# The causal mask of the second chunk: an affine select on GpSimd in place of mask matmuls on TensorE

**Trace summary.** How to read it: one execution, slowest core, us unless ns; L and a number is a source line. 1 busy time by engine, 2 the same in 40 slices (tenths; PEclk the granted TensorE clock), 3 DMA queues, 4 the chain that set the end, 5 groups by cost and what they waited for, 6 DMA issues and landing times.

```text
span 472.7 us, 6312 instructions; the slowest of 8 cores (464.8 to 472.7 us)
## 1 busy us (share of the span) xinstructions
PE 409.8 (87%) x2177; PEld 188.9 (40%) x2177; DVE 294.1 (62%) x570; ACT 188.4 (40%) x368; POOL 139.6 (30%) x189
## 2 busy tenths in 40 slices
PE   1868999969788699999799999999987979999924
PEld 0333555534344133434334434443333544555401
DVE  3669688763766257674546655638574644576894
ACT  3343344457555355532542533434552032112223
POOL 2016557551244233132022032113121411131254
PEclk9997999979999799999899999999997999999966
DMA  8607523379965644223002002020102000000002
GB/s 226 196 22 198 143 74 61 103 131 223 134 150 96 136 112 145 67 90 88 25 0 69 0 24 67 1 78 13 44 3 89 0 1 0 1 1 1 0 0 89
DMA packets 33023, 34.29 MB, mean 73 GB/s; under 512 B 5344, under 2 KB 23776, under 8 KB 32992
## 3 DMA queue, kind: packets, MB, share of 16 engines
q1 hardware_dynamic: 32992, 33.90, 29.4%
HBM read 27.59 MB, written 6.29 MB: 72 GB/s over the span
## 4 chain that ended last, share of the span: by engine, by line
PE 59%; DVE 13%; issue 7%; ACT 6%; SPq 5%; DMA 4%; POOL 4%; POOLq 0%; ACTq 0%
PE bank L698 10%; PE bank L725 9%; PE bank L741 9%; PE bank L657 9%; PE bank L566 6%; PE bank L639 4%; SPq L480 4%; PE bank L687 3%; PE bank L577 3%; POOL shared L1488 2%; ACT attend_sb L878 2%; PE bank L749 1%; DMA shared<-in_ctx 1%; DMA attend_sb<-qk_scratch 1%; POOL head_fac L1442 1%
## 5 line engine op out<-in xcount | busy, mean ns | idle before, releaser
L878 ACT ACTIVATE attend_sb<-bank 128x512 f32<-128x512 f32 (+1 forms) x192 | 83.5, 492 | 119.3 <-PE bank L641 61.9
L657 PE MATMUL bank<-attend_sb,v_all 128*64 128x512 f32 (+3 forms) x384 | 85.3, 526 | 0.0
L639 PE MATMUL bank<-attend_sb 128*128 128x512 f16 (+1 forms) x192 | 53.8, 342 | 10.6 <-DMA attend_sb<-qk_scratch 9.8
L566 PE MATMUL bank<-shared 128*128 128x512 f16 x192 | 47.8, 411 | 3.0 <-DVE shared L1056 3.0
L1452 POOL TENSOR_TENSOR small<-small,eps 128x1 f32<-128x1 f32 x32 | 6.9, 216 | 120.7 <-DVE small L1196 120.6
L1442 POOL TENSOR_TENSOR head_fac<-head_var,half 128x4 f32<-128x4 f32 x16 | 17.7, 1109 | 74.1 <-DVE head_var L1155 74.0
L639 PEld LDWEIGHTS bank<-attend_sb 128*128 128x128 f16 x192 | 18.2, 99 | 42.6 <-ACT attend_sb L878 21.1
L725 PE MATMUL bank<-shared 128*128 128x512 f16 x144 | 32.1, 379 | 0.2 <-DVE shared L1188 0.2
L741 PE MATMUL bank<-shared 128*128 128x512 f16 x144 | 32.1, 379 | 0.0
L566 PEld LDWEIGHTS bank<-shared 128*128 128x128 f16 x192 | 19.8, 104 | 28.1 <-issue 6.1
L657 PEld LDWEIGHTS bank<-attend_sb,v_all 128*64 128x64 f32 x384 | 19.6, 138 | 26.1 <-issue 21.3
(11 more groups left out here) (190 smaller groups left out, 715.5 us busy)
## 6 DMA issues: line engine op xcount, KB each, us to landing
attend_sb<-qk_scratch SPq DMA_DIRECT2D x160, 64.0 KB, 2.6
shared<-in_ctx SPq DMA_DIRECT2D x16, 256.0 KB, 6.6
qk_scratch<-shared SPq DMA_DIRECT2D x16, 256.0 KB, 4.7
shared<-in_x SPq DMA_DIRECT2D x14, 256.0 KB, 3.8
shared<-in_L_xattn_W_t SPq DMA_DIRECT2D x4, 512.0 KB, 4.8
out<-shared SPq DMA_DIRECT2D x6, 256.0 KB, 2.1
attend_sb<-in_L_attn_Wq_t SPq DMA_DIRECT2D x2, 512.0 KB, 5.6
attend_sb<-in_L_attn_Wk_t SPq DMA_DIRECT2D x2, 512.0 KB, 9.0
```

The lines of the kernel that those rows point to most:

```text
L566: last = pe.matmul(dst, xnT[:, slot, a_, c], w_qkv[n][:, b_, c], start=(c == 0 and (a_, b_) == (0, 0)), stop=(c == KC - 1 and a_ == 1))
L639: last = pe.matmul(s_ps(n)[:, q0:CHUNK], key, qk[:, 0, m, q0:CHUNK], start=True, stop=not diagonal(p, j))
L657: last = pe.matmul(o_ps(p)[m * VD:(m + 1) * VD, q0:CHUNK], v_all[:, j, h * VD:(h + 1) * VD], probs_of(p, j, m), start=(j == 0), stop=(j == ...
L878: act.activation(probs_of(p, j, m), s_ps(n)[:, span(p, j):CHUNK], ACT.Exp, scale=MAP_SCALE).then_inc(expd, 1)
```

**Timings so far.**

| | before |
|---|---|
| time, median of 3 runs | 471.03 us (470.96 to 471.62) |
| the profiled execution: its time, its span | 474.54 us, 472.7 us |
| spans of the 8 cores | 464.8 to 472.7 us |
| TensorE matmuls busy | 409.8 us (87% of the span) |
| VectorE busy | 294.1 us (62%) |
| ScalarE busy | 188.4 us (40%) |
| GpSimd busy | 139.6 us (30%), 189 instructions |
| all mask matmuls (L641) | 128, of which 64 in the second chunk |

**Task.**

```
q = apply_rotary(rmsnorm(q), cos, sin); k = apply_rotary(rmsnorm(k), cos, sin)   # 16 maps of width 32
scores = jnp.einsum('bhqd,bhkd->bhqk', q, k)
causal = jnp.tril(jnp.ones((T, T), bool))
scores = jnp.where(causal[None, None], scores, -jnp.inf)
attn = jax.nn.softmax(scores.astype(jnp.float32), axis=-1)
attn = attn.reshape(B, H, 2, T, T)
attn = attn[:, :, 0] - lam * attn[:, :, 1]      # 8 heads of two maps each
out = jnp.einsum('bhqk,bhkd->bhqd', attn, v)
out = layernorm(out) * (1.0 - LAMBDA_INIT)
x = x + out @ Wproj.T
x = x + cross_attention_with_ffn(layernorm(x), context)
x = x + int8_product(layernorm(x), rhs)
```

**Modification.** In the second chunk (p >= 8) the score matmul of a diagonal tile closes its own accumulation, and the matmul that added -60000 to the future is left out. After the exponentials of both maps GpSimd zeroes the future in the ring buffer in place, with one affine select over both maps' first 128 columns. The value matmuls of such a tile wait for the select (`cleared`) instead of the exponentials (`expd`). The select is the first thing that GpSimd does in its slot. The first chunk keeps the mask matmuls.

```
+CLEAR_FROM = HEADS
...
@@ -407,6 +408,14 @@
 
         def diagonal(p, j):
             return j >= key_tiles(p) - CT
+
+        def cleared_by_pool(p, j):
+
+            return p >= CLEAR_FROM and diagonal(p, j)
+
+        def diagonals(p, j):
+
+            return CT * (p - CLEAR_FROM) + max(j + 1 - (key_tiles(p) - CT), 0)
 
         def probs_of(p, j, m):
             return prob[:, (keys_before(p) + j) % RING, m, 0:CHUNK - span(p, j)]
@@ -636,14 +645,18 @@
                 q0 = span(p, j)
                 block_ = 1 if j // CT == p // HEADS else 2
                 key = qk[:, block_, m, j % CT * P:(j % CT + 1) * P]
-                last = pe.matmul(s_ps(n)[:, q0:CHUNK], key, qk[:, 0, m, q0:CHUNK], start=True, stop=not diagonal(p, j))
-                if diagonal(p, j):
+                last = pe.matmul(s_ps(n)[:, q0:CHUNK], key, qk[:, 0, m, q0:CHUNK], start=True,
+                                 stop=cleared_by_pool(p, j) or not diagonal(p, j))
+                if diagonal(p, j) and not cleared_by_pool(p, j):
                     last = pe.matmul(s_ps(n)[:, q0:q0 + P], ident16[:, :], mask16[:, :], start=False, stop=True)
                 last.then_inc(scored, 1)
 
             def multiply(p, j):
                 h = p % HEADS
-                pe.wait_ge(expd, unit(p, j, 1) + 1)
+                if cleared_by_pool(p, j):
+                    pe.wait_ge(cleared, diagonals(p, j))
+                else:
+                    pe.wait_ge(expd, unit(p, j, 1) + 1)
                 if j == 0:
                     reached(pe, combined, p - 2 if p < HEADS else p - 1)
                     if p == 2:
@@ -1436,6 +1449,13 @@
                 reached(pool, qkT_ready, 2 * (t - 1))
                 pool.tensor_tensor(qkr[:, t % 2], cos_part, sin_part, ALU.add).then_inc(qkr_ready, 1)
 
+            def clear_future(p, j):
+
+                pool.wait_ge(expd, unit(p, j, 1) + 1)
+                ahead = prob[:, (keys_before(p) + j) % RING, :, 0:P]
+                pool.affine_select(out=ahead, in_=ahead, compare_op=ALU.is_ge, fill=0.0, base=0, pattern=[[0, 2], [1, P]],
+                                   channel_multiplier=-1).then_inc(cleared, 1)
+
             def factor_heads(p):
                 pool.wait_ge(head_var_ready, 2 * p + 2)
                 reached(pool, heads_normed, p)
@@ -1488,6 +1508,9 @@
                 pool.tensor_scalar(v_ctx[:, 0, u_], c_sb[:, u_ % 2], gain[:, :], None, ALU.mult).then_inc(v_hi, 1)
 
             def slot(n):
+                p, j = attend_at(n)
+                if p < PAIRS and cleared_by_pool(p, j):
+                    clear_future(p, j)
                 if n >= ATTEND_SLOTS:
                     attend(n)
                 for u_ in context_at(n, 0):
```

More of the change, by code:

```diff
@@ L351, in decoder_layer @@
             "scored expd multiplied o_copied o_turned head_sums_ready inv_ready ratio_ready minus_ready combined completed")
-        weight_centred = sem("weight_centred")
+        weight_centred, cleared = sem("weight_centred"), sem("cleared")
         c_loaded = [sem(f"c_loaded{i}") for i in range(2)]
```

**Estimate beforehand.** TensorE was taken as the limit, busy 41.26 of 42 us up to 352 us. Terms: -3.6 + 1.7 + 1.7 + 1.3 + 1.0 = +2.1 us, less 1.7 for existing waits: +0.4, or 471.4 us, range 468.4 to 474.8.

**Outcome.** About level: a run takes 0.47% more time than it did.

The changed kernel takes 1.0047 of the time of the kernel before (95% interval 1.003 to 1.0064): 473.89 us median of 20 runs against 471.67 us of 20 runs of the kernel before beside them, 2.2 us more.

A forecast was written before the change was run, and what follows sets the result against it.

The forecast's parts named there:

- three chances: For the whole kernel's time: faster 0.36, within 0.2% 0.21, slower 0.43.
- TensorE's saving: On TensorE, 64 mask matmuls go at 0.06 us each in sequence, all on the path: -3.6 us.
- The select's latency in slots without token work: Between exponentials and value matmuls, about 14 of 32 slots each give back their 0.12 us: +1.7 us.
- The select behind older statistics in slot 92: In GpSimd's queue a power stands ahead of a select; value matmuls wait until about 350.7: +1.7 us.
- Statistics behind selects: In GpSimd's queue, exponentials (1.09 us) plus select can precede statistics whose chain TensorE already awaits 0.85 us: +1.3 us.
- "Other places": Elsewhere in the kernel, no place named: +1 us.
- The four costs: Select latency +1.7, select behind the power +1.7, statistics behind selects +1.3, other places +1.0 us.
- that deduction: On TensorE, waits it already has will hide part of the stalls: 1.7 us taken off.

The follow-up runs named there:

- the first four experiments: Changed kernel without selects 37 and 92: 0.9995; kernel before with only those: 1.0052; changed kernel, GpSimd queue reordered: 1.0033; kernel before without second-chunk masks: 0.9958.

**Why the range held and the number in it missed.**

**The main cause.** (A slot is one of the 96 key-tile steps of the attention; slots 32 to 95 are the second chunk.) The kernel got 2.2 us slower (1.0047, interval 1.003 to 1.0064) because the selects joined the queue of GpSimd, which takes its instructions in the order of the program, at two places where that queue was already on TensorE's path. From the start of slot 36 to that of slot 39 the kernel needs 7.81 us instead of 5.84, and from slot 93 to slot 94 it needs 3.19 instead of 1.55. With the selects of slots 37 and 92 given back to mask matmuls the kernel took 0.9995 of the time before (0.9974 to 1.0017), so the loss was gone. With that of slot 36 given back as well it took 0.9989 (0.9975 to 1.0002), and both stretches went back to 5.83 and 1.44 us. With only the selects of slots 37 and 92 on GpSimd, and every other mask still on TensorE, it took 1.0052 (1.003 to 1.0074), so two selects made it as slow as all 32. Part of the 7.81 us is not the wait itself: four cores took 7.38 us, and four, whose clock fell to half behind the wait, 8.22 to 8.38.

**Outcome.** The prediction said 471.4 us, near no change, within 468.4 to 474.8 us. Of its three chances slower had the largest, 0.43, and slower it was. The measured ratio times the 471.03 us of before is 473.2 us: inside the range, 1.8 us above the number.

**TensorE's saving, forecast at 3.6 us (64 masks at 0.06 us): 2.0 us.** With the masks left out and nothing put in their place the kernel took 0.9958 (0.9938 to 0.9977). The price of a mask was right: most steps behind a diagonal slot shrank by 0.11 to 0.12 us. That all of it was on the path was wrong. At some places TensorE then waits longer for a chain of other engines: before the transposes of the cross-attention's exponentials the wait grew from 0.85 to 1.24 us. The stretch before 352 us, in which TensorE was 98% busy, had stood for the whole chunk in the forecast, and the chunk held such waits.

**The select's latency in slots without token work, forecast at +1.7 us: about +0.7 us.** Outside the two places the full change gained 1.0 us over the steps from slot 36 to 95, and the kernel without masks or selects 1.7 us. The difference is what the other selects cost. About 0.2 us of that stands in the step behind the first place, where four cores were at half clock. A select took 0.41 us where 0.5 was assumed. On core 3 the value matmuls stood idle for a select in three slots only, for 0.20, 1.53 and 1.68 us, and the two long ones are those of the two places. That 14 slots would each give back their 0.12 us did not happen: most steps behind a diagonal slot stayed 0.11 us shorter.

**The select behind older statistics in slot 92, forecast at +1.7 us: +1.64 us in that step.** The power that waited for VectorE's statistics stood ahead of a select that had been due for 1.7 us, and TensorE sat idle for 1.68 us on the slowest core. With the select put ahead of the power, and all 32 selects still there, the step fell from 3.19 to 1.51 us. The kernel as a whole still took 1.0033 (1.0009 to 1.0056), since the other place had not got better.

**Statistics behind selects, forecast at +1.3 us in slot 55: none there.** The select goes ahead of a normalisation's statistics on GpSimd, VectorE needs them, and TensorE waits for VectorE. That wait of TensorE was 0.85 us before; with the change it is 0.95 us, as the last row shows, and with neither masks nor selects it is 1.13 us. The delay on GpSimd came as forecast: on core 3 the statistics waited there for 1.26 us, from 212.08, when VectorE had them ready, to 213.34, where before they waited 0.08 us. But VectorE had work of its own until 214.71, a copy, and used the power right behind it, so the delay was hidden. Core 3 with the change:

```profile
212.97 0.41 POOL L1456 TENSOR_SCALAR_AFFINE_SELECT attend_sb<-attend_sb 128x256 f32<-128x256 f32 x1 [5.99 <-ACT attend_sb L891]
...
213.34 0.19 POOL L1472 TENSOR_TENSOR small<-small,eps 128x1 f32<-128x1 f32 x1
...
213.61 0.56 POOL L1474 TENSOR_TENSOR small<-small,half 128x1 f32<-128x1 f32 x1
...
214.03 0.68 DVE L1047 COPY rhs_scale<-bank 128x512 f32<-128x512 f32 x1
...
214.63 0.74 DVE L1221 SCALAR_TENSOR_TENSOR shared<-shared,small,rows 128x512 f32<-128x512 f32 x1
...
216.21 0.66 PE L700 MATMUL bank<-ident,shared 128*128 128x128 f32 x4 [0.95 <-DVE shared L1224]
```

**"Other places", forecast at +1 us without naming one: +2.0 us in slots 36 to 38.** There GpSimd has a scaling of 1.56 us and a power of 1.03 us of its own, and VectorE and TensorE wait for the power (heads normalised, then turned). The mechanism of the term before, a select that delays other work of GpSimd, did occur here, at a place that the forecast did not name: with all selects but those of slots 37 and 92, TensorE waits 1.10 us for the normalised heads, and the stretch takes 6.92 us. With both selects in the same 4 us, neither of two orders works. With the select of slot 37 behind scaling and power, TensorE waits 1.53 us for it. With it in front, TensorE waits 1.95 us for the normalised heads, and the stretch takes 7.78 us. A third order, power and selects ahead of the scaling, was not run.

**The step that failed** is the first, that the whole saving of the masks lies on the path. It was sized 1.6 us too large, 3.6 for 2.0, and the number missed by 1.8. The waits that TensorE already had swallowed the rest of the saving. The forecast had thought of such waits, but only on the side of the costs, where it took 1.7 us off. The four costs added up to 5.7 us, 4.0 after that deduction, and measured 4.3. That this sum came out near is partly luck, for its parts did not: the latency was 1.0 us and the statistics 1.3 us too large, the unnamed places 1.0 us too small.

**What to carry over.**

Before work moves to an engine that is 30% busy, list for each new instruction what stands ahead of it in that in-order queue and what stands behind it, and who waits for either. The mean load says nothing about it: here 29 of 32 instructions cost about 0.7 us together, and three cost more than all the saving. Where two operations in the same stretch both have waiting consumers, another order can just move the wait, as it did here; leaving those selects as masks on TensorE removed it. And count a saving on a busy engine only up to the next point where it waits for a chain of others.

**What the runs showed of the hardware.**

**A short stall can cost twice.** After the wait in slot 38 four of the eight cores (1, 4, 5 and 7) ran for a while at half clock (1.2 instead of 2.4 GHz). On core 1 the value matmuls behind the wait took 1.40 us, on core 3 at full clock 0.87 us; the step from slot 38 to 39 was 3.95 us against 3.11. From slot 36 to 40 the four cores at full clock took 8.27 or 8.28 us, the four others 9.72 to 9.84, and every core before the change 6.84 or 6.85. So on half of the cores the clock cost 1.5 us on top of the 1.4 us of the waits. The timeline row and the windows of core 1 (165 to 169 and 169 to 173 us):

```profile
168.90 1.40 PE L670 MATMUL bank<-attend_sb,v_all 128*64 128x384 f32 x4 [1.53 <-POOL attend_sb L1456]
```

```profile
165.00:169.00 4.00, 2.12 (x10) 0.54 (x12) 1.60 (x4) 1.95 (x5) 3.56 (x6) 1.00 0.04 16
169.00:173.00 4.00, 4.00 (x16) 1.50 (x16) 1.48 (x3) 0.97 (x4) 0.79 (x2) 0.57 0.07 16
```

TensorE had been busy for 2.12 of 4 us before the clock fell to a mean of 0.57. Core 3 had the same 1.53 us wait and kept the full clock, so one such wait does not settle it. The Trainium skill, page "TensorE: Matmul & The Clock Gate", Part 1, describes the half rate as the default state, which activity releases; the fall behind a wait agrees with that. Behind the wait of slot 92 the clock fell on the slowest core (0.72 from 346 to 352 us) and on core 3, not on the others. How much of the 2.2 us is due to the clock stays open, as it also falls at other times, before the change too. The other runs bear on it. Over all cores of the 26 undisturbed runs of the kernel before that were taken beside the first four experiments, the mean clock was 0.9570 and the mean span 467.1 us; over those of the 18 of the changed kernel, taken at another time, 0.9562 and 469.5 us. If all time at less than the full clock counted, that would be 20.1 and 20.6 us of each span. So an estimate from these figures is that about 0.5 us of the loss, the smaller part, is the clock's.

**Instructions of GpSimd and VectorE can lengthen beside each other.** A select took 0.40 to 0.59 us (median 0.41) for the same 128x256 elements. On VectorE an instruction that reads two tensors of four columns (L1155 of the kernel before) took 0.16 us in the median and 0.56 us where it began during GpSimd's scaling:

```profile
164.59 1.57 POOL L1488 TENSOR_SCALAR shared<-shared,gain 128x512 f16<-128x512 f32 x1
...
164.72 0.56 DVE L1155 SCALAR_TENSOR_TENSOR head_var<-head_sq,head_eps 128x4 f32<-128x4 f32 x1 [0.29 <-POOL head_fac L1442]
```

The Trainium skill, page "GPSIMD Engine Reference", section "Specifications", says that the two engines share their SBUF interfaces and contend when VectorE reads two SBUF inputs. These rows agree with it, though no run here isolates the port.
